# A three-layer decoder step: tokens of the middle layer sorted by kind, so that each tile meets one weight set

### Which function is being tuned?

```python
x = x + attention(_layernorm(x))          # 16 heads of 128
def _L0_xattn_ref(hidden_states, token_ids, Wg, Wu, Wd):   # all three weights are ctx_2048
    E = 4
    tid = jnp.clip(token_ids, 0, VOCAB - 1)
    expert_ids = jnp.minimum(tid // tokens_per_expert, E - 1)
    for e in range(E):
        g = silu(einsum('bsd,fd->bsf', hidden_states, Wg[e]))
        u = einsum('bsd,fd->bsf', hidden_states, Wu[e])
        y = einsum('bsf,df->bsd', g * u, Wd[e])
        out = jnp.where((expert_ids == e)[..., None], y, out)
x = x + _L0_xattn_ref(_layernorm(x), token_ids, ...)
x = x + ffn(_layernorm(x))                # router: top 4 of 32 experts, plus one shared expert
```

### Which lines change?

Within each half of 512 tokens the rows of the residual are sorted by kind. TensorE counts ranks in the last attention group, GpSimd works out destinations (`places`) and the limits of the runs (`segments`), scatters the rows of `x_acc` to DRAM by indirect DMA, and SyncE loads them back. A half of four tiles then has 7 segments (a tile with one kind); 14 segments replace the 16 steps. In each, ScalarE copies the tile's transposed rows, TensorE makes 6 products of 256 columns, two transposes and 6 products of 256 columns with weights picked by a register, and VectorE multiplies by the segment's 0/1 mask and adds the result to the residual tile. The residual stays sorted through the last layer; with a small table of slots it is written to DRAM and gathered back in token order by 8 more indirect DMAs while the 64 tiles run. Further: parts of the norms use GpSimd's power in place of ScalarE's square root, GpSimd makes one half of the last norm's rows, ScalarE and not VectorE copies the row tiles (`row_copy`), the shared expert's products stand in another order, dummy matmuls are added where TensorE waits (`keep_warm`, `still_warm`), and the gathers of GpSimd start at other turns of TensorE.

```diff
             sp.wait_ge(v_w, 4 * G + 1)
+            sp.wait_ge(p_seg, 1)
             EB = NE // 4
             for q in range(4):
                 es = slice(q * EB, (q + 1) * EB)
@@ -549,13 +631,13 @@
             for half in range(2):
...
-                sp.wait_ge(v_ln, (4 + half + 1) * LN_STEPS)
+                ln_ready(sp, 2, half, HT)
                 sp.dma_start(h_dram.rearrange("(t p) d -> p t d", p=P)[:, ts, :], h_row[:, ts, :]).then_inc(d_h, 16)
             sp.wait_ge(d_spare, 16 * (TILES * SLOTS // T))
             for u in range(STEPS):
                 sp.sem_inc(d_y[u], 16)
-            AFTER = 2
+            AFTER = 1
...
+                        sp.wait_ge(v_slot, S_TAB)
+                        sp.wait_ge(v_sh, NT)
+                        sp.dma_start(x2_dram.rearrange("(t p) d -> p t d", p=P), x_all[:, :, :]).then_inc(d_x2, 16)
                     sp.wait_ge(a_y, it * STEPS + u + 1)
                     sp.dma_start(y_dram[bass.ds((it * STEPS + u) * SLOTS, SLOTS), :], ysb[:, u, :]).then_inc(d_y[u], 16)
...
+                pool.wait_ge(p_own, done[0])
+            def ln_pool(pool, n, half):
+                hs = slice(half * HT, (half + 1) * HT)
+                pool.wait_ge(v_ln, ln_start(n, half) + 2 * HT + 1)
+                own(pool.tensor_tensor(rstd[:, hs], var[:, hs], minus_half[:, hs], ALU.pow))
+                own(pool.tensor_tensor(nt1[:, hs], rstd[:, hs], rstd[:, hs], ALU.mult))
+                own(pool.tensor_tensor(nt1[:, hs], nt1[:, hs], var[:, hs], ALU.mult))
+                own(pool.tensor_scalar(nt1[:, hs], nt1[:, hs], -0.5, 1.5, ALU.mult, ALU.add))
+                own(pool.tensor_tensor(rstd[:, hs], rstd[:, hs], nt1[:, hs], ALU.mult))
+                for t in range(half * HT, (half + 1) * HT):
+                    pool.tensor_scalar(h_row[:, t, :], x_acc[:, t, :], mv[:, t, 0:1], rstd[:, t:t + 1],
+                                       ALU.subtract, ALU.mult).then_inc(p_rows, 1)
...
+            def places():
+                pool.wait_ge(v_rank, 1)
+                rank = ranked[:, 0:NROUTE * NT].rearrange("p (g t) -> p g t", t=HT)
+                total = ranked[:, NROUTE * NT:].rearrange("p (e h) -> p e h", h=NH)
+                own(pool.memset(first[:, 0, :], 0.0))
...
+                own(pool.tensor_tensor(spot[:, :, :], rank,
+                                       first[:, :, :].rearrange("p e h -> p (e h)").unsqueeze(2).to_broadcast([P, NROUTE * NH, HT]), ALU.add))
+                own(pool.tensor_tensor(spot[:, :, :], spot[:, :, :], of_kind[:, :, :].rearrange("p e (h t) -> p (e h) t", t=HT), ALU.mult))
+                own(pool.tensor_tensor(spot_2[:, :, :].rearrange("p e (h t) -> p (e h) t", t=HT), spot[:, 0:4, :], spot[:, 4:8, :], ALU.add))
+                own(pool.tensor_tensor(spot_1[:, :], spot_2[:, 0, :], spot_2[:, 1, :], ALU.add))
+                for half in range(NH):
+                    hs = slice(half * HT, (half + 1) * HT)
+                    ins = pool.tensor_scalar(dest[:, hs], spot_1[:, hs], float(half * HALF), None, ALU.add)
+                ins.then_inc(p_dest, 1)
...
+            def scatter(half):
+                pool.wait_ge(p_dest, 1)
+                for t in range(half * HT, (half + 1) * HT):
+                    if t % 2 == 0:
+                        pool.wait_ge(v_w, Plan(G - 1).w_done_count(t // 2, True))
+                    pool.indirect_dma_start(out=xs_dram, out_offset=bass.IndirectOffsetOnAxis(ap=dest[:, t:t + 1], axis=0),
+                                            in_=x_acc[:, t, :], in_offset=None).then_inc(d_xs[half], 16)
...
+                if pl.last:
+                    segments()
             for g in range(G):
                 body(Plan(g))
-            pool.wait_ge(p_mask, G * MASK_STEPS)
-            for n in range(RSTEPS):
-                half, e, ft = routed(n)
-                pool.wait_ge(a_z, n + 1)
-                pool.tensor_tensor(gact[:, n % 4, :], gact[:, n % 4, :], mask[:, e, half * HALF:(half + 1) * HALF],
-                                   ALU.mult).then_inc(p_gm, 1)
-                some = SLOTS // RSTEPS
+            for half in range(NH):
+                scatter(half)
+            ln_root(pool, 1, 1)
+            for n in range(PIECES):
+                wait(pool, t_z, min(n + 1, NSEG))
+                some = SLOTS // PIECES
                 pool.iota(iota_s[:, n * some:(n + 1) * some, :], pattern=[[1, some], [0, CH]], base=n * some, channel_multiplier=0,
                           allow_small_or_imprecise_dtypes=True).then_inc(p_many, 1)
+                if n == SEGS + 1:
+                    ln_pool(pool, 2, 0)
+            ln_root(pool, 2, 1)
             pool.wait_ge(d_h, 32)
             pool.wait_ge(v_r, R_SOURCE)
             for n in range(ROWS):
-                wait(pool, t_x, n - AHEAD + 1)
+                wait(pool, t_x, n - min(STEPS, 4 + n // 6) + 1)
                 pool.indirect_dma_start(out=xg[:, n % STEPS, :], out_offset=None, in_=h_dram,
                                         in_offset=bass.IndirectOffsetOnAxis(ap=source[:, n:n + 1], axis=0),
                                         bounds_check=T - 1, oob_is_err=False).then_inc(d_g[n % STEPS], 16)
+            pool.wait_ge(d_x2, 16)
+            for t in range(NT):
+                pool.wait_ge(t_gu, SH + 3 * STEPS + t * 7 // 8)
+                pool.indirect_dma_start(out=x_all[:, t, :], out_offset=None, in_=x2_dram,
+                                        in_offset=bass.IndirectOffsetOnAxis(ap=dest[:, t:t + 1], axis=0)).then_inc(d_xt, 16)
             at = [pool.alloc_register(f"need{i}") for i in range(2)]
             pool.wait_ge(v_slot, S_NEED)
...
             def pre(n):
-                half, e, ft = routed(n)
-                wait(pe, v_t, n - 3)
+                pe.wait_ge(a_copy, n + 1)
+                wait(pe, v_t, n - 1)
                 for kt in range(KT):
-                    mm = mm3(Z_BANKS[n % 4][:, :], cT_hi[:, e, kt, ft * P:ft * P + P], cT_lo[:, e, kt, ft * P:ft * P + P],
-                             hT_hi[:, kt, half * HALF:(half + 1) * HALF], hT_lo[:, kt, half * HALF:(half + 1) * HALF],
-                             kt == 0, kt == KT - 1)
+                    mm = mm3(Z_AT[n % 2][:, 0:D], h_seg[:, n % 2, kt * P:kt * P + P], h_seg[:, n % 2, (KT + kt) * P:(KT + kt) * P + P],
+                             kind_part(cT_hi, n, kt), kind_part(cT_lo, n, kt), kt == 0, kt == KT - 1)
                 mm.then_inc(t_z, 1)
+            def mid(n):
+                pe.wait_ge(v_t, n + 1)
+                wait(pe, v_g, n - 1)
+                for kt in range(KT):
+                    mm = pe.transpose(TURN_AT[n % 2][:, kt * P:kt * P + P], gm[:, n % 2, kt * P:kt * P + P], ident[:, :])
+                mm.then_inc(t_turn, 1)
             def post(n):
-                half, e, ft = routed(n)
                 pe.wait_ge(v_g, n + 1)
-                for j in range(4):
-                    yb = ENDS[half][j // 2][:, (j % 2) * D:(j % 2) * D + D]
-                    mm = mm3(yb, gu_hi[:, n % 2, j * P:(j + 1) * P], gu_lo[:, n % 2, j * P:(j + 1) * P],
-                             cT_hi[:, e, ft, :], cT_lo[:, e, ft, :], False, e == NROUTE - 1 and ft == KT - 1, True)
+                wait(pe, v_y, n - 1)
+                for kt in range(KT):
+                    mm = mm3(y_at(n), gu_hi[:, n % 2, kt * P:kt * P + P], gu_lo[:, n % 2, kt * P:kt * P + P],
+                             kind_part(cT_hi, n, kt), kind_part(cT_lo, n, kt), kt == 0, kt == KT - 1)
                 mm.then_inc(t_y, 1)
             pe.wait_ge(d_r, 32)
...
+            ln_tensor(pe, 1, 0, ENDS[0])
+            keep_warm(WAIT_COPY)
             pe.wait_ge(v_c, NROUTE)
-            for n in range(RSTEPS + BEHIND):
-                if n % (RSTEPS // 2) == 0 and n < RSTEPS:
...
                     pe.wait_ge(v_rw, 1)
-                if n < RSTEPS:
+                if n == SEGS - 1:
+                    load_kinds(2)
+                if n == SEGS + 3:
+                    load_kinds(3)
+                if n < NSEG:
                     pre(n)
-                if n in (1, RSTEPS // 2 + 1):
-                    zero(0 if n == 1 else 1)
-                if n == 2:
+                if n == NSEG:
+                    ln_tensor(pe, 2, 0, ENDS[0])
+                if 1 <= n <= NSEG:
+                    mid(n - 1)
+                if n >= 2:
+                    post(n - 2)
+                if n == SEGS - 2:
                     ln_tensor(pe, 1, 1, ENDS[1])
-                if n >= BEHIND:
-                    post(n - BEHIND)
...
+            def load_tiles(w):
+                apart(act)
+                act.reg_load(tile_at_reg[w % 2 * PACK:w % 2 * PACK + PACK],
+                             seg_copy[0:1, :, :].rearrange("p h i -> p (h i)")[:, w * PACK:(w + 1) * PACK])
+            def segment_copy(n):
+                at = act.snap(tile_at_reg[word(n) % STEPS], min_val=0, max_val=(NT - 1) * 2 * KT * P)
+                act.wait_ge(v_lnlo, 6 + 2 * half_of(n))
```

(143 more changed lines are left out.)

438 lines of the change are left out of this document (303 added, 135 removed).

### Where does the old version spend its time?

How to read it: one execution, slowest core, us unless ns; L and a number is a source line. 1 busy time by engine, 2 the same in 40 slices (tenths; PEclk the granted TensorE clock), 3 DMA queues, 4 the chain that set the end, 5 groups by cost and what they waited for, 6 DMA issues and landing times.

```text
span 530.3 us, 11470 instructions
## 1 busy us (share of the span) xinstructions
PE 499.6 (94%) x3274; PEld 443.8 (84%) x3274; DVE 422.2 (80%) x1046; ACT 289.3 (55%) x793; POOL 201.5 (38%) x233
## 2 busy tenths in 40 slices
PE   7799999999999999999999998899987799999997
PEld 6688899899899899898898897678975588888886
DVE  6589988988988988988988987874688586677555
ACT  2566656656656655656666556254444244455552
POOL 3318621611612513513503600064510466627662
PEclk9999999999999999999999999999999999999999
DMA  6361311210210211211200792199921155436665
GB/s 192 99 170 40 92 32 32 69 30 30 69 30 30 69 30 30 69 30 30 69 0 1 257 323 96 26 296 305 297 69 41 43 147 159 160 110 184 192 187 166
DMA packets 59411, 57.01 MB, mean 108 GB/s; under 512 B 4128, under 2 KB 57072, under 8 KB 59248
## 3 DMA queue, kind: packets, MB, share of 16 engines
q1 hardware_dynamic: 55936, 48.03, 30.2%
q0 software_dynamic: 3168, 8.42, 6.1%
q10 hardware_dynamic: 272, 0.13, 0.1%
HBM read 46.21 MB, written 18.74 MB: 122 GB/s over the span
## 4 chain that ended last, share of the span: by engine, by line
PE 67%; DVE 19%; ACT 6%; issue 5%; POOL 1%; DVEq 0%; ACTq 0%; POOLq 0%
PE bank L791 14%; PE bank L792 13%; PE bank L793 13%; PE bank L965 11%; PE bank L973 5%; DVE rmax L1394 3%; DVE qk_lo L1386 3%; DVE nmax L1398 3%; PE bank L871 3%; ACT qk_hi L1190 2%; ACT prob L1198 2%; DVE pT_lo L1426 2%; PE bank L1146 1%; PE bank L969 1%; PE bank L797 1%
## 5 line engine op out<-in xcount | busy, mean ns | idle before, releaser
L1198 ACT ACTIVATE prob<-bank,nmax 128x256 f32<-128x256 f32 x128 | 59.5, 470 | 107.7 <-DVE nmax L1398 107.7
L607 POOL TENSOR_TENSOR w_lo<-st_c,w_hi 128x512 fp32r<-128x512 f32 x32 | 41.3, 1289 | 194.3 <-ACT w_hi L1161 194.3
L965 PE MATMUL bank<-moe_w,xT 128*128 x252 | 65.2, 381 | 1.2 <-DVE xT L1622 1.2
L1386 DVE SCALAR_TENSOR_TENSOR qk_lo<-bank,b_col,qk_hi 128x512 fp32r<-128x512 f32 x64 | 47.9, 748 | 16.0 <-ACT qk_hi L1190 15.3
L791 PE MATMUL bank<-hT_hi,w_lo 128*128 128x512 f32 x128 | 52.8, 413 | 5.8 <-DVE qk_lo L1386 2.9
L1394 DVE TENSOR_REDUCE rmax<-bank 128x2 f32<-128x512 f32 x64 | 43.9, 686 | 14.2 <-PE bank L793 14.1
L965 PEld LDWEIGHTS bank<-moe_w,xT 128*128 128x128 f32 x252 | 45.4, 190 | 6.8 <-issue 1.6
L689 POOL DMA_INDIRECT x_in<-h_dram,source x32 | 32.4, 1011 | 48.4 <-DVE source L1574 28.1
L792 PE MATMUL bank<-hT_lo,w_hi 128*128 128x512 f32 x128 | 50.7, 396 | 0.0
L793 PE MATMUL bank<-hT_hi,w_hi 128*128 128x512 f32 x128 | 50.4, 394 | 0.0
L1190 ACT ACTIVATE qk_hi<-bank,b_col 128x512 fp32r<-128x512 f32 x64 | 44.0, 687 | 7.7 <-PE bank L793 6.2
(11 more groups left out here) (219 smaller groups left out, 1543.3 us busy)
## 6 DMA issues: line engine op xcount, KB each, us to landing
y_dram<-ysb SPq DMA_DIRECT2D x63, 128.0 KB, 2.5
moe_w<-in_w_gate SPq DMA_DIRECT2D x8, 512.0 KB, 8.4
moe_w<-in_w_up SPq DMA_DIRECT2D x8, 512.0 KB, 7.6
moe_w<-in_w_down SPq DMA_DIRECT2D x4, 1024.0 KB, 8.8
st_c<-in_wq_codes SPq DMA_DIRECT2D x16, 128.0 KB
st_c<-in_wk_codes SPq DMA_DIRECT2D x16, 128.0 KB
st_c<-in_wv_codes SPq DMA_DIRECT2D x8, 256.0 KB
st_c<-in_wo_codes SPq DMA_DIRECT2D x8, 256.0 KB
```

What stands on the lines that cost most here:

```text
L965: mm = pe.matmul(o, xT_of(kt), w, start=kt == 0, stop=kt == KT - 1)
L1198: ex = act.activation(prob[:, i % 4, qt, :], bS[i % 2][:, qt * S:(qt + 1) * S], ACT.Exp, bias=nmax[:, i % 2, qt:qt + 1], scale=SCALE, accu ...
L1386: dve.scalar_tensor_tensor(out=qk_lo[:, hp, m, n * HALF:(n + 1) * HALF], in0=src[:, :], scalar=b_col[:, bass.ds(g_h + m * H, 1)], in1=qk_h ...
```

### What were the times without the change?

| | before |
|---|---|
| median of 3 runs | 532.93 us (532.72 to 533.77) |
| the profiled execution | 531.99 us, span 530.3 us |
| TensorE busy | 499.6 us, 94% of the span |
| VectorE busy | 422.2 us, 80% |
| ScalarE busy | 289.3 us, 55% |
| GpSimd busy | 201.5 us, 38% |
| granted TensorE clock | 1.00 in every stretch |

### Did it help?

Run time went down by 3.2%.

| | before | after |
|---|---|---|
| median of 4 runs | 533.35 us | 517.01 us (515.74 to 517.76) |
| ratio to before | 1 | 0.968 (95% interval 0.964 to 0.972) |
| the profiled execution, its span | 531.99, 530.3 us | 517.17, 515.4 us |
| TensorE busy | 499.6 us | 487.2 us |
| VectorE busy | 422.2 us | 398.7 us |

The change saves 16.3 us by the medians and 14.9 us between the two profiled spans. One of the four runs before took 536.61 us; without it their median is 532.93 us, and the saving 15.9 us. The next fence holds windows of the kernel after, with the columns of the earlier trace rows: the sort, the 14 segments, last norm and router, the wait for the first row gather, the tiles with row gathers, the other tiles, the end.

A forecast was written before the change was run, and what follows sets the result against it. It took TensorE to bound the kernel where the change acts first, and summed 532.9 - 18.6 + 2.5 - 3 + 2 - 2 - 0.5 = 513.3 us. It predicted 513.5 us, between 507 and 521.

The forecast's parts named there:

- the step on the end of the kernel: 64 tiles and end: row copies on ScalarE gain nothing, the last sums keep their work; 0.5 us less for both.
- The pace of a segment: Middle layer: TensorE about 1.65 us a segment, VectorE some 1.9 us; 1.85 us taken for each of 14 segments.
- the 26 us that I had put down for the segments: Middle layer: 14 segments at 1.85 us each take 26 us.
- my 44.6: Middle layer before the change: 16 steps of 2.79 us take 44.6 us on TensorE.
- the layer's term: Middle layer: 14 segments in place of 16 steps, 18.6 us less.
- The sort ahead of it: Before the segments: half 0 is scattered, loaded back and only then normed; 2.5 us later than before.
- my two terms together: Middle layer and the sort ahead of it: 18.6 us less and 2.5 us later.
- Behind the last sum: End of the middle layer: only the last tile's sum and statistics remain and a table load goes; 3 us back.
- The weights' load and the store behind it: DMA engines: weights wait for half 1's scatter and reload, end near 394, row store behind them; 2 us lost.
- From the first gather to the first tile: Before the 64 tiles: shared products placed beside the gathers regain 2 us.
- the last sums keep their work: End of the kernel: last sums unchanged; with the 64 tiles, 0.5 us less for both.
- whether they would stall the tiles: Slower case: delayed weights and row store, 8 more gathers stalling the 64 tiles; over 20 us given back, 536 us; chance 0.03.

### Why was the prediction nearly right, and which step failed?

The measured time, 517.0 us, lies within the forecast range of 507 to 521 us, 3.5 us above its likeliest value of 513.5. The direction, the place and the main size were right; the step on the end of the kernel failed, and some terms ahead of it were off and nearly cancelled.

**The main cause** of the gain is that a token of the middle layer now meets its own kind's weights alone: 14 segments with 3072 columns each (and two transposes) replace 16 steps of 6144 columns. From the first masked product to the last sum the layer takes 29.1 us instead of 45.0. These 15.9 us are nearly the whole difference of the times (16.3 us). That such a saving passes to the end was shown with the kernel before, and nothing else of the change: with one of the four kinds left out its layer was 9.1 us shorter and the kernel 9.0 us faster, with two left out 11.5 us shorter and 11.0 us faster.

**The pace of a segment.** I had reckoned 1.65 us for TensorE and 1.85 us with VectorE's share. Measured: 13 intervals in 24.5 us, 1.89 us each. VectorE's rows show two kinds of interval:

```profile
350.77 0.48 DVE L1751 SCALAR_TENSOR_TENSOR prob<-x_in,seg_mask,bank 128x256 f32<-128x256 f32 x1
...
353.84 0.46 DVE L1751 SCALAR_TENSOR_TENSOR prob<-x_in,seg_mask,bank 128x256 f32<-128x256 f32 x1
...
367.44 0.48 DVE L1751 SCALAR_TENSOR_TENSOR prob<-x_in,seg_mask,bank 128x256 f32<-128x256 f32 x1 [0.51 <-ACT x_in L1527]
...
369.07 0.48 DVE L1751 SCALAR_TENSOR_TENSOR prob<-x_in,seg_mask,bank 128x256 f32<-128x256 f32 x1 [0.48 <-ACT x_in L1527]
```

Late in the layer 1.63 us lie between two products, which is TensorE's need. Early, with the second half's norm in VectorE's order, it is up to 3.07 us; between the first two products shown VectorE also makes four small steps of that norm and two of its rows (0.95 us). GpSimd's power for it (1.05 us for four numbers a partition) runs beside VectorE's other work, which waits for it some 0.1 us. With TensorE's first product of each segment computed twice, 10.0 us of added work cost 5.6 us: 1.4 us in the first half of the layer and 4.3 us in the second. From the first product to the last sum the layer took 3 us more than the 26 us that I had put down for the segments, because 4.6 us lie between the last masked product and the last sum, and I had counted no time for them. In the kernel before this end took 5.7 us, and yet its 45.0 us came out near my 44.6: its first steps stand 1.98 us apart and not 2.79, as TensorE had made their first products ahead. So the layer's term, 18.6 us less, was 2.7 us too large by these marks.

**The sort ahead of it.** I had said 2.5 us later; the first product came 1.4 us earlier. The scatter (four in 5 us) and the reload took what I had thought. But before, the first masked product also waited: ScalarE's order put the root of the second half's norm (at 343.87 us, when VectorE had its variance) and a table load (1.28 us) ahead of the first silu, and GpSimd's mask (1.31 us) stood behind it. I had charged the new path with its waits and left the old path's out. How much of the gain is the layer's and how much stands ahead of it hangs on the mark. On TensorE the layer's first matmul does come later, by 3.3 us, as these rows of before and after show, and from there to the last sum the layer is 20.6 us shorter:

```profile
341.41 0.47 PE L791 MATMUL bank<-hT_hi,cT_lo 128*128 128x512 f32 x1
```

```profile
344.74 0.38 PE L980 MATMUL bank<-cT_hi,pT_lo 128*128 x1 [0.27 <-ACT pT_lo L1521]
```

Either way the last sum ends 17.3 us earlier, where my two terms together had 16.1.

**Behind the last sum** I had put 3 us back, for a shorter last sum and its statistics and for a table load that goes. From the last sum to the first row gather the kernel before takes 21.9 us and the changed one 21.3, so 0.7 us came back there, and 0.9 us of the shorter last sum (0.42 for 1.29 us) is in the layer's figure. The variance is ready 0.95 us behind the last sum instead of 1.9, but GpSimd's power takes 1.03 us where ScalarE's root took 0.21. The table load (1.28 us) stood behind that root, and the chain that ended last doesn't pass through it.

**The weights' load and the store behind it.** I had charged 2 us for them. They bound nothing: the stores of the normed rows were issued from 382.7 us, the DMA engines were quiet from 392, and the first row gather was released by the table at 396.55 us. The DMA engines moved 300 GB/s beside the segments, where I had carried over the 269 GB/s of the dense layer's stretch.

**From the first gather to the first tile** I had put 2 us back for products placed beside the gathers; the trace has 2.6 us (5.4 instead of 8.0 us). No run took this part alone.

**The failed step: "the last sums keep their work".** They do, but what feeds them doesn't. The prediction gave 0.5 us of gain to the tiles and the end; they lost 5.7 us, 1.3 in the tiles and 4.4 behind them. The slot table now goes to DRAM with the residual and comes back in token order by the same eight gathers (444.1 to 453.8 us). VectorE reads it at 457.9 us, and the steps on it, which stand at set tiles, end at 466.1 us, in the 40th tile. The kernel before had it ready at 454.5 us, in its 21st tile. GpSimd then has 32 gathers to make at 1.25 us each, 40 us of work, and began them at 468.0 us. Before, it was held to the tiles' 1.41 us and had room. With the table read where it is made (the rows are then gathered for other tokens, the work being the same), and the pace limit of the gathers lowered from 38 to 34 tiles to let them use it, the first gather came at 460.3 us, and the kernel took 513.7 us instead of 517.3; what lies behind the last tile shrank to 10.8 us, against 14.7 with the change and 10.3 before it. So the late start of a full GpSimd is the cause of about 3.6 of the 4.4 us. The table alone would have let the first gather start some 4 us earlier, as the limit of 38 tiles was reached at 464.2 us in that run; the rest of the 8 us needs the lower limit. I had seen the eight gathers added and asked only whether they would stall the tiles. For the 1.3 us in the tiles no run was made, and the cause stays open. The trace shows where they are: 0.8 us up to the 32nd tile, where the five intervals from 416.4 to 425.9 us are 1.7 to 2.1 us long and not 1.63, and 0.5 us behind it, where the two transposes of the table now come.

Two things of the profile helped and misled here. The row of a gather is short (0.95 us), while its data land 3.3 us after issue; the last one landed 3.43 us after 507.40. The Trainium skill, Perfetto Trace Analysis, "Summary: the profiler window per engine type", says that for DMAs issued by GpSimd the reported end is the end of descriptor generation and the movement is hidden; the trace agrees in that the row of 0.94 us ends well before the landing. And the releaser named for the first gather (SyncE's stores) wasn't the one that held it: with the table and the limit earlier it started 8.1 us earlier, the stores being as they were.

**The dummy matmuls**, which the prediction left out, are worth 2 to 3 us of the gain. Without them the changed kernel took 519.6 us instead of 517.3: TensorE waits 4.2 and 2.4 us for the sorted rows, and the granted clock is 0.60 until 349 us and 0.73 to 0.84 in the router's stretch, where the trace of the changed kernel has 1.00. The Trainium skill, TensorE: Matmul & The Clock Gate, "Why this matters for your kernels", warns of idle gaps between bursts of matmuls; the trace agrees, and shows beside it that the price is small where another engine sets the pace.

### What carries over to other kernels?

When a change brings a stage forward by 20 us, list what feeds each later stage and ask whether that comes forward too: a table that took a new way through DRAM came 12 us later, and 40 us of gathers that could only start behind it turned 4 us of the gain into waiting. A path that is moved has to be priced against the waits of the old path, not against its work alone. And an engine's freed time is worth its full length only where that engine set the pace: of 10.0 us added to TensorE the kernel felt 5.6.

### What did the runs show of the hardware that I had not expected?

- In the kernel before with two kinds left out, TensorE waited 4.0 us, and ran at the lower of its two levels (1.2 GHz) behind it: matmuls of 256 columns 0.21 us apart instead of 0.12. Full speed came back and went again: the granted clock was 0.58 up to 380 us and 0.62 up to 382, 1.00 up to 384, 0.50 from 386 to 388, 1.00 from 389 to 395, 0.50 from 396 to 398, and 1.00 from 400 us.
- GpSimd's power on 4 numbers per partition took 1.05 us, where its product on the same shape took 0.20 us; its normed row of 256 numbers took 1.2 us against 0.4 us on VectorE.
- GpSimd's indirect DMAs of 128 rows, back to back, stood 1.25 us apart here (0.95 us and a gap of 0.30 us), and one more register operation ahead of each left that as it was (517.28 us against 517.01).
